# ScalarE and VectorE take a tile's step three groups after its end instead of two

## The diff under test

`LAG` goes. ScalarE and VectorE keep the tile ends of the last groups in a ring of four registers and read the one of three groups ago, where before a ring of two gave the one of two groups ago. TensorE's own lag stays at two. The guard that looks at how many tiles end within a reach of groups is written with `PE_LAG + 1`, which has the value of before, three.

```diff
--- before.py
+++ after.py
@@ -14,7 +14,7 @@
 STAGE = 8
 NEXTS = 2
 COUNT = 32
-LAG = 2
+RING = 4
 PE_LAG = 2
 SUMS = 2
 PAIRED = 2
@@ -523,8 +523,8 @@
                 act.reg_mov(seen, 0)
                 base = act.snap(passes * (layer * BODIES * SLOTS))
 
-                before = [act.alloc_register(f"act_before{layer}_{s}") for s in range(LAG)]
-                for s in range(LAG):
+                before = [act.alloc_register(f"act_before{layer}_{s}") for s in range(RING)]
+                for s in range(RING):
                     act.reg_mov(before[s], 0)
                 with act.Fori(0, passes) as r:
                     with act.Fori(0, BODIES) as i:
@@ -544,13 +544,13 @@
                                     act.activation(part_hi[:, s % SPLIT, :], rows[:, s, 0:PAIRED * D],
                                                    ACT.Copy).then_inc(hi_made, 1)
 
-                            done = act.snap(before[s % LAG], min_val=0, max_val=LAST)
+                            done = act.snap(before[(s + 1) % RING], min_val=0, max_val=LAST)
                             first = act.snap(seen, min_val=0, max_val=LAST)
                             with act.If(done > first):
                                 with act.Fori(first, done) as t:
                                     step(as_tile(act, t))
                                 act.reg_mov(seen, done)
-                            act.reg_mov(before[s % LAG], hi_of(act, i * SLOTS + s, r))
+                            act.reg_mov(before[s % RING], hi_of(act, i * SLOTS + s, r))
                 first = act.snap(seen, min_val=0, max_val=LAST)
                 with act.If(first < LAST):
                     with act.Fori(first, LAST) as t:
@@ -653,7 +653,7 @@
             link(dve.tensor_scalar(worst2, worst2, -1.0, -1.0, ALU.mult, ALU.add))
             link(dve.tensor_tensor(worst, worst, worst2, ALU.max))
 
-            reach = LAG + 1
+            reach = PE_LAG + 1
             link(dve.tensor_tensor(steps_f[:, 0:GROUPS - reach], hi_f[:, reach:GROUPS], hi_f[:, 0:GROUPS - reach],
                                    ALU.subtract))
             link(dve.tensor_reduce(worst2, steps_f[:, 0:GROUPS - reach], AX.X, ALU.max))
@@ -783,8 +783,8 @@
                     dve.wait_ge(bias_loaded, 16)
                 dve.reg_mov(seen, 0)
 
-                before = [dve.alloc_register(f"dve_before{layer}_{s}") for s in range(LAG)]
-                for s in range(LAG):
+                before = [dve.alloc_register(f"dve_before{layer}_{s}") for s in range(RING)]
+                for s in range(RING):
                     dve.reg_mov(before[s], 0)
                 base = dve.snap(passes * (layer * BODIES * SLOTS))
                 with dve.Fori(0, passes) as r:
@@ -820,14 +820,14 @@
                             if layer == 0:
                                 continue
 
-                            done = dve.snap(before[s % LAG], min_val=0, max_val=LAST)
+                            done = dve.snap(before[(s + 1) % RING], min_val=0, max_val=LAST)
                             first = dve.snap(seen, min_val=0, max_val=LAST)
                             with dve.If(done > first):
                                 with dve.Fori(first, done) as t:
                                     step(as_tile(dve, t))
                                 dve.reg_mov(seen, done)
                             dve.reg_alu(group_hi, code, 1, ALU.logical_shift_right)
-                            dve.reg_mov(before[s % LAG], dve.snap(group_hi, min_val=0, max_val=LAST) + r)
+                            dve.reg_mov(before[s % RING], dve.snap(group_hi, min_val=0, max_val=LAST) + r)
 
                     dve.wait_ge(onehot_made, dve.snap(base + r * GROUPS + GROUPS))
                     chained(dve.tensor_scalar(dst_rel[:, :], dst_rel[:, :], float(P), None, ALU.subtract))
```

## The computation

```python
def _gcn_layer(x, W, b, src, dst, n_nodes):
    h = x @ W
    deg = jax.ops.segment_sum(ones, dst, num_segments=n_nodes) + SELF_LOOP_W
    dinv = jnp.where(deg > 0, jax.lax.rsqrt(deg), 0.0)
    norm = dinv[src] * dinv[dst]
    agg = jax.ops.segment_sum(h[src] * norm[:, None], dst, num_segments=n_nodes)
    return agg + h * (SELF_LOOP_W * dinv * dinv)[:, None] + b
...
x = relu(gcn(relu(gcn(x, W1, b1)), W2, b2)) + x      # then layer norm
...
agg = jax.ops.segment_sum((x @ W_l.T + b_l)[src], dst, num_segments=N_NODES)
out = agg / jnp.maximum(deg, 1.0)[:, None] + x @ W_r.T   # plus x, then layer norm
```

## Baseline

| | before |
|---|---|
| median of three runs, us | 3355.92 (3352.02 to 3356.09) |
| profiled execution: its own time / its span, us | 3353.36 / 3351.6 |
| TensorE busy | 3102.3 us, 93% |
| GpSimd busy | 2341.8 us, 70% |
| VectorE / ScalarE busy | 53% / 49% |
| gathers | 2418, 950 ns each |
| TensorE waiting for ScalarE's `part_hi` (L955 on L544) | 147.6 us, 102 times, longest 15.0 |
| ScalarE waiting for the rows' DMA (L541) | 850.4 us, 348 times |
| ScalarE waiting for the tile's sum (L417 on TensorE's L959) | 137.0 us, 42 times |
| chain that ended last | TensorE 43%, GpSimd 30%, issue 15% |

### Profiler output for the unedited kernel

How to read it: one execution, slowest core, us unless ns; L and a number is a source line. 1 busy time by engine, 2 the same in 40 slices (tenths; PEclk the granted TensorE clock), 3 DMA queues, 4 the chain that set the end, 5 groups by cost and what they waited for, 6 DMA issues and landing times.

```text
span 3351.6 us, 83518 instructions
## 1 busy us (share of the span) xinstructions
PE 3102.3 (93%) x9628; PEld 1668.6 (50%) x9629; DVE 1782.1 (53%) x5065; ACT 1634.0 (49%) x2464; POOL 2341.8 (70%) x2469
## 2 busy tenths in 40 slices
PE   8399999999999969999999999978999999999999
PEld 7244444454444434454455445534555555555554
DVE  8644444444444435555555555544555555555554
ACT  0055454455555534555555555544555555555554
POOL 0277777777777757777777777747777777777772
PEclk9999999999999989999999999999999999999999
DMA  4777777777777767888888888857777777777773
GB/s 164 273 233 238 239 240 240 238 240 240 240 235 242 233 186 236 252 261 252 251 251 251 254 253 252 254 189 221 232 240 239 235 239 238 234 232 233 234 227 114
DMA packets 284596, 783.90 MB, mean 234 GB/s; under 512 B 62378, under 2 KB 62547, under 8 KB 283753
## 3 DMA queue, kind: packets, MB, share of 16 engines
q0 software_dynamic: 196560, 644.25, 64.0%
q10 hardware_dynamic: 55824, 102.78, 8.9%
q1 hardware_dynamic: 31368, 29.86, 2.9%
HBM read 725.30 MB, written 51.38 MB: 232 GB/s over the span
## 4 chain that ended last, share of the span: by engine, by line
PE 43%; POOL 30%; issue 15%; DMA 4%; ACTq 2%; ACT 2%; DVE 2%; SPq 1%; DVEq 1%; POOLq 1%; PEldq 0%
POOL rows L390 29%; PE agg_ps L959 18%; PE prod_ps L902 7%; PE agg_ps L955 5%; PE agg_ps L956 5%; PE prod_ps L906 5%; DMA rows<-table,src_body 3%; PE turn_ps L871 2%; ACT part_hi L544 1%; PE turn_ps L914 1%; PE agg_ps L926 1%; SPq L337 1%; ACTq L237 1%; PE turn_ps L918 1%; DMA table<-rows 1%
## 5 line engine op out<-in xcount | busy, mean ns | idle before, releaser
L390 POOL DMA_INDIRECT rows<-table,src_body x2418 | 2297.6, 950 | 940.3 <-issue 905.3
L541 ACT ACTIVATE hi_ps<-rows 128x512 fp32r<-128x512 f32 x1248 | 707.8, 593 | 1234.9 <-DMA rows<-table,src_body 850.4
L959 PE MATMUL agg_ps<-rows,whole_hot 128*128 128x512 f32 x2340 | 1130.7, 603 | 0.0
L804 DVE TENSOR_TENSOR part_lo<-rows,hi_ps 128x512 fp32r<-128x512 f32 x1248 | 799.7, 680 | 584.6 <-ACT hi_ps L541 583.0
L955 PE MATMUL agg_ps<-part_hi,onehot 128*128 128x512 f32 x1248 | 653.8, 524 | 171.2 <-ACT part_hi L544 147.6
L544 ACT ACTIVATE part_hi<-rows 128x1024 fp32r<-128x1024 f32 x624 | 649.6, 1041 | 0.0
L798 DVE TENSOR_SCALAR onehot<-window,dst_rel 128x128 fp32r<-128x128 bf16 x1248 | 322.4, 312 | 590.3 <-issue 485.9
L959 PEld LDWEIGHTS agg_ps<-rows,whole_hot 128*128 128x128 f32 x2340 | 450.0, 192 | 327.0 <-issue 271.6
L956 PE MATMUL agg_ps<-part_lo,onehot 128*128 128x512 f32 x1248 | 496.2, 398 | 0.0
L955 PEld LDWEIGHTS agg_ps<-part_hi,onehot 128*128 128x128 f32 x1248 | 238.3, 191 | 414.6 <-issue 386.2
L798 DVE TENSOR_SCALAR whole_hot<-window,dst_rel 128x128 f32<-128x128 bf16 x1248 | 315.1, 303 | 0.0
(11 more groups left out here) (116 smaller groups left out, 1882.3 us busy)
## 6 DMA issues: line engine op xcount, KB each, us to landing
tail<-table SPq DMA_DIRECT2D x4992, 2.0 KB
rows<-table,src_body POOLq DMA_INDIRECT x2418
mine<-table ACTq DMA_DIRECT2D x98, 256.0 KB
table<-z ACTq DMA_DIRECT2D x98, 256.0 KB
pair<-x_rows ACTq DMA_DIRECT2D x49, 256.0 KB
pair<-table ACTq DMA_DIRECT2D x49, 256.0 KB
y_rows<-z ACTq DMA_DIRECT2D x49, 256.0 KB
rows<-x_rows SPq DMA_DIRECT2D x3, 2048.0 KB, 19.5
```

The source lines that it names most:

```text
L390: pool.indirect_dma_start(place, None, table[layer], bass.IndirectOffsetOnAxis(ap=src_body[:, b, s, c:c + 1], axis=0))\
L541: act.activation(hi_ps[:, (s * PAIRED + c) % HI_BANKS, :], rows[:, s, c * D:(c + 1) * D], ACT.Copy).then_inc(hi_ps_made, 1)
L804: dve.tensor_tensor(part_lo[:, s % SPLIT, c * D:(c + 1) * D], rows[:, s, c * D:(c + 1) * D], hi_ps[:, (s * PAIRED + c) % HI_BANKS, :], ALU ...
L959: last = pe.matmul(to, hot, from_rows, start=False, stop=closes and c == CHUNKS - 1)
```

## Measured

About level: a run takes 0.28% more time than it did.

The changed kernel takes 3363.72 us (median of 7, 3362.72 to 3364.43); the kernel before, run beside it, 3353.58 us (median of 7, 3352.02 to 3356.09). The ratio is 1.0028, 95% interval 1.0019 to 1.0038: 10 us slower. The profiled execution took 3363.72 us, with a span of 3361.9 us.

The account below looks back on a forecast made before the run. GpSimd's gathers, about 1.25 us each, were taken to bind the first two layers and TensorE the third. From 3356 us, plus about 5 for drains, minus about 4 won back, came 3357 us, 8 times in 10 between 3338 and 3377 us.

Parts of the forecast that it names:

- TensorE's product would wait for the split and the step behind it: Where rows arrive late, TensorE's multiply of 3.70 us waits for ScalarE's split of about 2.2 us and its step.
- The eight row buffers absorb it and the gathers keep their pace: Between GpSimd and TensorE: eight buffers of rows cover TensorE's falling behind, so gathers stay at about 1.25 us each.
- The strongest way to the other side: ScalarE's split groups: three in hand bridge 5.67 us pauses, ending stalls and back-pressure; about 3338 us; faster by over 0.2%: 0.24.
- A drain of 0 to 5 us in each of the first two layers: At the ends of layers one and two: an estimated 0 to 5 us each, entered as plus about 5 us.
- Nothing in the third layer, because TensorE is full there: Third layer: no drain cost expected, as TensorE was read as busy 967 of 970 us.
- About 4 us won back in the second layer, out of a reserve of 22 us: Second layer: a larger stock of split groups may regain a few of at most 22 us, entered as minus about 4.
- the case given 0.30: Whole kernel: the changed kernel comes out slower by over 0.2%, chance 0.30.

## Review

### Why the prediction was right in its mechanism and wrong in its sum

The main cause: in each of the kernel's three passes over the edges (its layers), ScalarE's step for a finished tile, which copies out the turned sums (`aggT`), now stands behind its split of the next edge group's rows into two parts. So TensorE's weight product, which needs `aggT`, waits for that group's rows. Where TensorE is short of time afterwards, the wait isn't got back. That was so above all at the third layer's start: 3.30 us of waiting for `aggT` and 2.91 us more for the product behind it (6.51 instead of 3.60 us, at a granted clock of 0.56), of the kernel's 10 us. With ScalarE late in the first 16 groups of that layer only, the kernel took 5.6 us more than before; with the change everywhere but there, 5.9 us instead of 10. The rest is mostly the drain of the first layer (the time from its last gather to the next layer's first), 27.6 us instead of 25.0, at whose start TensorE was 2.6 us later than before.

- *TensorE's product would wait for the split and the step behind it.* Right. In the first two layers the wait for `aggT` rose from 2 times and 3.9 us to 50 times and 61.9 us, while the wait for split groups fell from 147.6 to 92.6 us.
- *The eight row buffers absorb it and the gathers keep their pace.* Right for the first two layers: first to last gather took 1027.0 and 1027.6 us, against 1026.5 and 1026.4 us.
- *The strongest way to the other side: three split groups in hand bridge ScalarE's pauses of 5.67 us, and the kernel gains 18 us.* Did not happen: TensorE's wait for split groups did fall, by 55 us, but the gathers didn't quicken. The pause of 5.67 us was also misread as rows that come late; the view gives it as "issue", time in which ScalarE waited for nothing that the profile shows.
- *A drain of 0 to 5 us in each of the first two layers.* Right in size: 2.6 and 0.4 us. With the steps of the last 32 groups early again, the first drain was 25.0 us. The 0.4 us is luck: the second drain's last product began 2.1 us later against the last gather, and ran 1.7 us quicker at a higher granted clock; with ScalarE late alone this drain took 36.8 us, 3.9 us more than before.
- *Nothing in the third layer, because TensorE is full there.* This is the step that failed; it cost 5.5 us. TensorE's 967 busy of 970 us were read from a window that began at 2350 us, but the layer's first gather was at 2252.90 us. In those first 100 us TensorE was busy for 78.85 us, at a mean clock of 0.89: it worked off each group as its rows came, and lost there what the full 900 us behind (747.43 us busy in 750 of them) could not win back. That an engine is full later makes an early loss dearer, not harmless.
- *About 4 us won back in the second layer, out of a reserve of 22 us.* Did not come: its gathers took 1.2 us longer. There was no such reserve. It was the part of a window from 1280 to 2240 us in which no gather ran, but the layer's last gather began at 2220.0 us, so some 19 of the 22 us lie behind it. Up to there GpSimd issued a gather every 1.25 us, and its 12 waits for TensorE were of 0.3 us at most, 3.7 us in all.
- *The clock was in no term.* A wait was priced at its length; in front of a product the 3.30 us cost 6.2 us.

The forecast was 3357 us, 1 us more than before, and no change above 0.2% as the likeliest (0.46). Measured were 10 us more, 0.28% (0.19 to 0.38%), the case given 0.30. The sum was short by the third layer's 5.5 us and the 4 us that weren't won. That 3363.72 us lay inside the range says little, for the range, 3338 to 3377 us, was 39 us wide; and the forecast looks nearer than it was because it set out from 3356 us, while the kernel before took 3353.58 us beside the changed one.

The theory that only the order of the engines' steps matters fell too. With TensorE's step moved to three groups as well the waits for `aggT` shrank to 4.1 us in the first two layers, yet the kernel took 3368.13 us, 16 us above the one before, 10 us of it in the third layer's gathers. Why a step that is late on all three engines costs this stays open. VectorE's move adds nothing to the change's loss: with ScalarE alone late the kernel took 3364.15 us, 12 us more than before. By itself it is no harmless move: with VectorE alone late the kernel took 3397.14 us, 45 us more, for a reason that no run settles.

### What to carry to other kernels

When a kernel has layers that start from nothing, put windows at each layer's first 100 us and at its drain before calling an engine full: the middle of a layer says nothing of either. Work that one engine can do while another's data are still on the way should not be made to depend on those data; one more group between a tile's end and its step did just that. Price a wait in front of matmuls by the wait and by the slower matmuls behind it.

### What the runs showed of the hardware

TensorE's clock fell soon after a wait shorter than 2 us. In the kernel before, at the third layer's start, where TensorE waited for split rows ahead of most groups, four matmuls soon after a wait of 1.82 us took 3.20 us instead of 1.88, at a mean granted clock of 0.57; their lines on the timeline, and the window:

```profile
2273.00 0.49 PE L955 MATMUL agg_ps<-part_hi,onehot 128*128 128x512 f32 x1 [1.82 <-ACT part_hi L544]
...
2274.03 3.20 PE L959 MATMUL agg_ps<-rows,whole_hot 128*128 128x512 f32 x4
...
2274.00:2277.30 3.30, 3.23 (x5) 0.86 (x3) 1.50 (x6) 1.42 (x3) 2.44 (x3) 0.57 0.76 237
```

Another wait of 1.82 us ten microseconds later (at 2283.16) was followed by four matmuls in 1.88 us, so the length of the last wait alone doesn't decide. The second layer's last product shows the same: behind a wait of 3.17 us its eight matmuls took 5.40 us in the kernel before, behind one of 3.06 us 3.70 us in the changed one.
